# A vision tower's token rows re-tiled from 98 to 128 partitions, with the left-over rows gathered, on eight Trainium2 cores

## The chip, the cores and the metric

The kernel runs on all eight cores of one Trainium2 chip. Each core works on its own 16 of the 128 images and no core speaks to another. The metric is device time in microseconds of the slowest core, from the start of the program to its end; the median of three runs is given. Engines are named as in the profile: PE is TensorE, PEld its weight loads, DVE VectorE, ACT ScalarE, POOL GpSimd, and SP the engine whose queue issues every DMA here.

## The reference: what is computed

```
patches = (128 images, 196 patches of 16x16x3 = 768 numbers)
h1   = patches @ W.T + b + pos                                 # 196 tokens of width 192
xn   = layernorm(h1)
y    = mamba2(xn)          # in-projection to 902 columns, causal conv of 4 taps, selective scan
                           # of 6 heads, gate silu(z), RMS norm, out-projection to 192
y    = y * sigmoid(xn @ gate_w + gate_b) @ out_w + out_b
h2   = residual of the normed row + y
rl   = layernorm(h2) @ router_w                                # 3 routed experts, 2 are kept
out  = h2 + shared_expert(layernorm(h2)) + sum_e comb[e] * routed_expert_e(layernorm(h2))
       # expert(x) = (silu(x @ gate) * (x @ up)) @ down, inner width 384
```

## The kernel before, in words

A core takes its 16 images as eight groups of two, so a group has T = 392 tokens. Products with a precision need are made of f16 halves: a tensor is split into `hi` (a copy to f16 by ACT) and `lo` (the difference, by DVE or POOL), and three to five matmuls replace one.

A group passes four stages, EARLY (split of the patches), FRONT (embedding, first norm, in-projection, convolution), BACK (scan, out-projection, residual, second norm, router) and LATE (the experts, `f0` to `f12` with `h0` to `h11`, and the down products `d00` to `d31`). One turn of the loop holds FRONT of group t, BACK of t-1 and LATE of t-2. What each engine does in a turn, and in what order, is the hand-written list `ORDER`; every engine walks the same list and does its own part of each step, so the list sets the place of a step on every queue at once. Groups 0 to 2 are started by a list of their own, `PROLOGUE`, and the last 84 us by `EPILOGUE`. Engines meet through semaphores alone. Intermediate products share three PSUM banks, called `mix` in the profile, which the steps take in turn.

The token rows, where a row is a token and the 192 features lie along it, stand in `TILES` = 4 tiles of `H` = 98 partitions: `h1` (embedding), `rows1` and `rows2` (normed rows), `base` (residual), `h2`. `embed` (L1321) makes each tile with 18 matmuls; `moments` (L909) finds means and variances with one `bn_stats` for each tile and six small operations; `transposes` (L1342) turns a tile into columns; `out_rows` (L1502) makes the four tiles of the last projection with six matmuls each; `residual` (L1134) adds them up, after POOL has raised `rinv` to a power.

The output, in contrast, stands in tiles of 128 rows (`FULL` = 3 of them) with 8 rows left over for each group (`REST` = 8, `RESTS` = 64 over all groups). So `keep` (L448) moves `h2` into `acc` with seven DMAs for each group, cut where tiles of 98 and of 128 rows meet. The experts' left-over columns are split by small operations of their own, `resth_hi` (ACT, L784) and `resth_lo` (POOL, L584), twelve of each for each group, and are multiplied with the last group's down products.

SP walks the list too: `embed1` loads the next group's patches, `store` waits for the group's last down product and writes the output, `keep` waits for that store.

## Time and profile before

| | |
|---|---|
| median of three runs | 562.5 us (561.65 to 563.41) |
| the profiled execution, its own time | 561.46 us |
| its span on the slowest core, core 7 | 559.7 us |
| spans of the eight cores | 557.1 to 559.7 us |
| busy share of the span | PE 89%, DVE 85%, PEld 67%, ACT 64%, POOL 54% |
| granted TensorE clock, core 7 | mean 0.956 of full speed; 1.00 from 140 to 420 us |

The 1.8 us between the span and the execution's own time lie before the first and after the last instruction. The first list takes 178 us; then come five turns of 60 us each, and then the last list with 84 us. Matmuls are pipelined and a matmul's duration overlaps the next one's, so what PE can give is read from start to start of neighbouring matmuls, not from their durations. Likewise a DVE operation starts before the record of the one ahead has ended.

### The profile page before, as it was taken

How to read it: one execution, taken by the hardware profiler on the slowest of the kernel's cores; microseconds unless marked ns; L12 is line 12 of the kernel's file. 1: busy time of each engine (PE TensorE's matmuls, PEld its weight loads, DVE VectorE, ACT ScalarE, POOL GpSimd, SP SyncE). 2: the span in 40 equal slices, each digit the busy share in tenths (PEclk: the TensorE clock that was granted, in tenths of full speed). 3: DMA queues.
4: the chain of work that ended last, by engine and by line, in shares of the span. 5: the costliest groups of instructions: out<-in, count | busy, mean ns of one | idle time of the engine just before them, and what ended most of it. 6: DMA issues, size and time to landing. Idle time of an engine off the chain costs nothing. (4 is left out here: it accounts for less than half of the span.)

```text
span 559.7 us, 12693 instructions; the slowest of 8 cores (557.1 to 559.7 us)
## 1 busy us (share of the span) xinstructions
PE 499.2 (89%) x4437; PEld 374.2 (67%) x4437; DVE 474.0 (85%) x1233; ACT 359.0 (64%) x917; POOL 303.3 (54%) x350
## 2 busy tenths in 40 slices
PE   1867587899899999999899999999999999998985
PEld 1845354766578767967687767867787767675754
DVE  2669879889798999899998999899989999976553
ACT  2158387568664975686686867588567758745421
POOL 8557355324951785357743875376525554573332
PEclk9959669979999999999999999999999999998999
DMA  8654020000001200030003000220000000000100
GB/s 228 229 155 137 10 87 0 23 2 1 2 1 45 88 1 2 29 102 3 1 2 129 3 0 2 57 75 2 2 31 15 2 2 22 23 2 1 35 8 27
DMA packets 9736, 22.23 MB, mean 40 GB/s; under 512 B 1382, under 2 KB 4582, under 8 KB 9672
## 3 DMA queue, kind: packets, MB, share of 16 engines
q1 hardware_dynamic: 9672, 21.41, 12.2%
q8 instruction: 36, 0.59, 0.4%
q14 instruction: 28, 0.23, 0.1%
HBM read 16.59 MB, written 2.41 MB: 34 GB/s over the span
## 5 line engine op out<-in xcount | busy, mean ns | idle before, releaser
L584 POOL TENSOR_TENSOR resth_lo<-fh,resth_hi 128x8 f16<-128x8 f32 x96 | 33.9, 353 | 108.1 <-ACT fh_hi L785 107.6
L586 POOL TENSOR_TENSOR fh_lo<-fh,fh_hi 128x384 f16<-128x384 f32 x96 | 88.3, 920 | 0.0
L1573 PE MATMUL down<-down_hi,fh_hi 128*128 128x192 f16 x288 | 71.0, 247 | 8.1 <-DVE acc L1251 7.7
L1024 DVE SCALAR_TENSOR_TENSOR conv<-xpad,cols,conv 128x392 f32<-128x392 f32 x96 | 73.6, 769 | 2.5 <-issue 0.2
L1575 PE MATMUL down<-down_hi,fh_lo 128*128 128x192 f16 x288 | 70.8, 246 | 0.0
L1574 PE MATMUL down<-down_lo,fh_hi 128*128 128x192 f16 x288 | 70.8, 246 | 0.0
L1228 DVE SCALAR_TENSOR_TENSOR ft<-ft,gate 128x392 f32<-128x392 f32 x96 | 53.4, 556 | 14.8 <-ACT ft L777 14.6
L754 ACT ACTIVATE decay<-mix,ncum 98x196 f32<-98x196 f32 x96 | 40.8, 425 | 36.6 <-PE mix L1449 28.1
L777 ACT ACTIVATE ft<-gate 128x392 f32<-128x392 f32 x96 | 47.4, 493 | 20.6 <-PE gate L1556 20.6
L1237 DVE TENSOR_TENSOR fh<-ft,up 128x392 f32<-128x392 f32 x96 | 52.7, 549 | 1.1 <-PE up L1556 0.6
L785 ACT ACTIVATE fh_hi<-fh 128x384 f16<-128x384 f32 x96 | 49.4, 515 | 0.0
L1334 PE MATMUL mix<-tok_hi,pat_hi 128*98 128x192 f16 x192 | 36.1, 254 | 14.3 <-ACT pat_hi L612 11.5
L1085 DVE SCALAR_TENSOR_TENSOR wgt<-decay,gm 98x588 f32<-98x588 f32 x48 | 42.3, 893 | 2.1 <-ACT decay L755 2.0
L705 ACT ACTIVATE convt<-conv 128x392 f32<-128x392 f32 x32 | 16.9, 529 | 34.8 <-DVE conv L1024 34.8
L520 POOL TENSOR_TENSOR pat_lo<-patches,pat_hi 128x1176 f16<-128x1176 f32 x15 | 37.0, 2484 | 3.5 <-ACT pat_hi L612 3.3
L1573 PEld LDWEIGHTS down<-down_hi,fh_hi 128*128 128x128 f16 x288 | 28.1, 98 | 14.5 <-DVE acc L1251 9.3
L1251 DVE SCALAR_TENSOR_TENSOR acc<-down,comb,acc 128x192 f32<-128x192 f32 (+1 forms) x75 | 28.5, 410 | 10.1 <-PE down L1575 9.3
L1334 PE MATMUL mix<-tok_lo,pat_hi 128*98 128x192 f16 x192 | 36.1, 253 | 0.0
L530 POOL TENSOR_TENSOR roots<-roots_in,power 98x8 f32<-98x8 f32 x8 | 13.2, 1647 | 41.3 <-DVE roots_in L934 39.6
L784 ACT ACTIVATE resth_hi<-fh 128x8 f16<-128x8 f32 x96 | 19.9, 207 | 24.1 <-DVE fh L1237 15.5
L1334 PEld LDWEIGHTS mix<-tok_hi,pat_hi 128*98 128x98 f16 x192 | 24.7, 129 | 15.0 <-issue 14.8
L537 POOL TENSOR_TENSOR base<-base,rowc 98x768 f32<-98x768 f32 x8 | 15.7, 1964 | 33.0 <-ACT base L678 33.0
(301 smaller groups left out, 1790.0 us busy)
## 6 DMA issues: line engine op xcount, KB each, us to landing
patches<-in_patches SPq DMA_DIRECT2D x16, 588.0 KB, 5.7
out<-acc SPq DMA_DIRECT2D x8, 288.0 KB, 2.1
ft<-in_experts_gate SPq DMA_DIRECT2D x2, 384.0 KB, 3.7
fh<-in_experts_up SPq DMA_DIRECT2D x2, 384.0 KB, 3.4
acc<-h SPq DMA_DIRECT2D x8, 73.5 KB
conv<-in_tok_w SPq DMA_DIRECT2D x1, 576.0 KB, 3.9
y<-in_out_weights SPq DMA_DIRECT2D x1, 576.0 KB, 13.2
zb<-in_w SPq DMA_DIRECT2D x1, 547.0 KB, 10.4
```

Of the source, the lines that this page charges most:

```text
L586: gp.tensor_tensor(fh_lo[:, e % 2, k, :], fh[:, (t - 1) % 2, 0:MAIN], fh_hi[:, e % 2, k, :], ALU.subtract).then_inc(flo_ready.sem, 1)
L754: A(decay[:, h % 2, s, 0:TOKENS], ps[0:H, t0:t0 + TOKENS], ACT.Exp, bias=ncum[:, 2 * s, h:h + 1])
L777: A(ft[:, t % 2, :], gate_ps[t % 2][:, 0:T], ACT.Tanh, scale=0.5).then_inc(ft_ready.sem, 1)
L785: A(fh_hi[:, e % 2, k, :], fh[:, (t - 1) % 2, 0:MAIN], ACT.Copy).then_inc(fhi_ready.sem, 1)
L1024: ins = V.scalar_tensor_tensor(out, xpad[:, k, :, tap:tap + TOKENS], col["conv_w"][:, TAPS * k + tap:TAPS * k + tap + 1], out, ALU.mult, A ...
L1085: V.scalar_tensor_tensor(wgt[:, h, :, :].rearrange("p s n -> p (s n)"), decay[:, h % 2, :, :].rearrange("p s n -> p (s n)"), 1.0, gm[:, :, ...
L1228: V.scalar_tensor_tensor(ft[:, t % 2, :], ft[:, t % 2, :], 1.0, gate_ps[t % 2][:, 0:T], ALU.add, ALU.mult).then_inc(fg_ready.sem, 1)
L1237: V.tensor_tensor(fh[:, t % 2, :], ft[:, t % 2, :], up_ps[t % 2][:, 0:T], ALU.mult).then_inc(fh_ready.sem, 1)
L1334: M(out, hi[:, k, j * H:(j + 1) * H], w[:, k * MODEL:(k + 1) * MODEL], start=first, stop=False, skip_group_check=True)
L1573: M(out, hi, down_hi[:, w], start=(k == 0), stop=False, skip_group_check=True)
L1574: M(out, hi, down_lo[:, w], start=False, stop=False, skip_group_check=True)
L1575: ins = M(out, lo, down_hi[:, w], start=False, stop=(k == NF - 1), skip_group_check=True)
```

## The change

Token rows stand in the output's tiles of 128 rows from the embedding on, and the 8 left-over tokens of each group are gathered over all groups into one fourth tile of 64 rows. That fourth tile is embedded once, with group 0, from a DMA of its own; its columns go into every group's transposed xn; in the back and late stages it is handled with group 7 alone, whose `late_columns` are 448 where the other groups have 384. `keep` is one DMA. The small operations for the left-over columns go, and two copies take the 8 columns of `gated` out instead. `moments`, the softplus's end, `cum` and `combine` lose one or two small DVE operations each; `cum` reads PSUM in place of the copy `csum`. `ORDER`, `PROLOGUE` and `EPILOGUE` are written anew.

```diff
+ROWS = [128] * FULL + [RESTS]
-GATED = T + TOKENS
+B_FROM = 192
+B_WIDTH = T - B_FROM
+LAST = MAIN + RESTS
...
+        def late_columns(g):
+            return LAST if g == GROUPS - 1 else MAIN
...
-                for j, a, b, tile, row in moves:
-                    if tile == FULL:
-                        row = g * REST
-                    sp_eng.dma_start(acc[row:row + b - a, tile, :], h2[a:b, j, :]).then_inc(kept.sem, 16)
+                n = late_tiles(g)
+                sp_eng.dma_start(acc[:, 0:n, :], h2[:, 0:n, :]).then_inc(kept.sem, 16)
...
-            sp_eng.dma_start(rowc[:, :], D["row_constants"]).then_inc(s_rows, 16)
+            sp_eng.dma_start(rest_raw, D["rest_patches"]).then_inc(rest_in, 16)
             sp_eng.dma_start(cols[:, :], D["column_constants"]).then_inc(s_cols, 16)
...
+            sp_eng.dma_start(rowc[:, :], D["row_constants"]).then_inc(s_rows, 16)
+            sp_eng.dma_start(early[:, 2 * KP * RESTS:2 * KP * RESTS + 2 * MODEL], D["rest_constants"]).then_inc(s_rows, 16)
             sp_eng.dma_start(outw_raw, D["out_weights"]).then_inc(s_outw, 16)
...
-                gp.tensor_tensor(sq[:, 0, :], sq[:, 0, :], sq[:, 2, :], ALU.add).then_inc(sqsum_ready.sem, 1)
+                gp.tensor_tensor(sq_rest[:, rest_of(g)], sq[:, 0, MAIN:T], sq[:, 2, MAIN:T], ALU.add)
+                gp.tensor_tensor(sq[:, 0, 0:MAIN], sq[:, 0, 0:MAIN], sq[:, 2, 0:MAIN], ALU.add).then_inc(sqsum_ready.sem, 1)
...
-                    gp.tensor_tensor(resth_lo[:, t - 1, rest_of(g)], fh[:, (t - 1) % 2, MAIN:T], resth_hi[:, t - 1, rest_of(g)],
-                                     ALU.subtract)
-                    gp.tensor_tensor(fh_lo[:, e % 2, k, :], fh[:, (t - 1) % 2, 0:MAIN], fh_hi[:, e % 2, k, :],
+                    c = slice(0, late_columns(g))
+                    gp.tensor_tensor(fh_lo[:, e % 2, k, c], fh[:, (t - 1) % 2, c], fh_hi[:, e % 2, k, c],
...
-                for j in range(TILES):
+                for j in range(late_tiles(g)):
                     ins = A(rows2[:, j, :], h2[:, j, :], ACT.Identity, bias=small2[:, 4, j:j + 1], scale=roots2[:, j:j + 1])
...
+            def moments(src, stats, small, chain, new, tiles):
+                for j in range(new):
                     ins = V.bn_stats(stats[:, j, :], src[:, j, :])
...
-                V.tensor_tensor(small[:, 0, :], me, mo, ALU.add).then_inc(chain.mark(), 1)
-                V.tensor_tensor(small[:, 1, :], me, mo, ALU.subtract).then_inc(chain.mark(), 1)
-                V.tensor_tensor(small[:, 2, :], ve, vo, ALU.add).then_inc(chain.mark(), 1)
+                V.tensor_tensor(small[:, 0:2, :], stats[:, :, 1:3].rearrange("p j c -> p c j"),
+                                stats[:, :, 4:6].rearrange("p j c -> p c j"), ALU.add).then_inc(chain.mark(), 1)
+                V.tensor_tensor(small[:, 2, :], stats[:, :, 1], stats[:, :, 4], ALU.subtract).then_inc(chain.mark(), 1)
...
-                V.tensor_copy(flat, mix(u, g)[0:H, 0:TILES * HEADS]).then_inc(emptied.sem(u, g), 1)
+                flat = mix(u, g)[0:H, 0:TILES * HEADS]
...
-                for j in (2 * s, 2 * s + 1):
-                    out = mix(u, g)[0:H, (j % 2) * MODEL:(j % 2 + 1) * MODEL]
+                for j in (0, 1) if s == 0 else (2,):
+                    out = mix(u, g)[:, (j % 2) * MODEL:(j % 2 + 1) * MODEL]
...
+                    if src is rows1:
+                        t = MAIN - g * REST
+                        nc.tensor.transpose(mix(u, g)[0:width, t:t + RESTS], src[0:RESTS, FULL, c:c + width], ident[0:RESTS, 0:RESTS])
+                    for j in range(FULL if src is rows1 else late_tiles(g)):
...
-                out = gate_ps[t % 2][:, 0:T], up_ps[t % 2][:, 0:T]
+                out = gate_ps[t % 2][:, c], up_ps[t % 2][:, c]
```

The three lists are new throughout, so places say more than lines of them. The first place is SP's queue at the end of the program. `acc<-h` is the move of `h2` into `acc`, `out<-acc` the store. Before:

```order
L442 DMA out<-acc 128x576
L457 DMA acc<-h 98x192
L457 DMA acc<-h 30x192
L457 DMA acc<-h 68x192
L457 DMA acc<-h 60x192
L457 DMA acc<-h 38x192
L457 DMA acc<-h 90x192
L457 DMA acc<-h 8x192
L442 DMA out<-acc 128x576
L444 DMA out_rest<-acc 64x192
```

And now:

```order
L452 DMA out<-acc 128x576
L465 DMA acc<-h 128x576
L452 DMA out<-acc 128x576
L465 DMA acc<-h 128x768
L452 DMA out<-acc 128x576
L454 DMA out_rest<-acc 64x192
```

Seven moves behind the last but one store are now one, and it carries the fourth tile too.

The second place is DVE's queue in a turn, from the request of `rinv` to the second norm. `rinv_in` is what POOL raises to a power, `h<-mix,rinv,base` the residual, `conv` the convolution of the third column block. Before:

```order
L1131 TENSOR_SCALAR rinv_in<-mix 98x4
L1024 SCALAR_TENSOR_TENSOR conv<-xpad,cols,conv 128x392 x3
L1139 TENSOR_SCALAR rinv<-rinv 98x4
L1148 SCALAR_TENSOR_TENSOR h<-mix,rinv,base 98x192 x4
L1228 SCALAR_TENSOR_TENSOR ft<-ft,gate 128x392
L912 BN_STATS stats<-h 98x6 x4
L916 TENSOR_TENSOR small<-stats 98x4
L917 TENSOR_TENSOR small<-stats 98x4
L918 TENSOR_TENSOR small<-stats 98x4
L920 TENSOR_SCALAR small<-small 98x4
L921 TENSOR_TENSOR small<-small 98x4
L923 SCALAR_TENSOR_TENSOR small<-small 98x4
```

And now:

```order
L1056 SCALAR_TENSOR_TENSOR conv<-xpad,cols,conv 128x392 x3
L1164 TENSOR_SCALAR rinv_in<-mix 128x3
L1289 SCALAR_TENSOR_TENSOR acc<-down,comb,acc 128x192
L1076 SCALAR_TENSOR_TENSOR xs<-convt,conv 128x392
L1173 TENSOR_SCALAR rinv<-rinv 128x3
L1183 SCALAR_TENSOR_TENSOR h<-mix,rinv,base 128x192 x3
L1026 TENSOR_TENSOR dta<-dth,aneg 98x24
L948 BN_STATS stats<-h 128x6 x3
L952 TENSOR_TENSOR small<-stats 128x2x3
L954 TENSOR_TENSOR small<-stats 128x3
L956 TENSOR_TENSOR small<-small 128x3
L958 SCALAR_TENSOR_TENSOR small<-small 128x3
```

There is one tile less, two small operations are gone, and the three operations of the convolution stand ahead of the request of `rinv` instead of behind it.

The third place is DVE's queue where a turn begins; `h<-mix,rowc` adds the position rows to the embedding, `rs` belongs to the router's weights, `gm` to the scan. Before:

```order
L905 TENSOR_TENSOR h<-mix,rowc 98x384
L1202 TENSOR_TENSOR rs<-rs 128x3
L1203 TENSOR_TENSOR rs<-rs 128x3
L905 TENSOR_TENSOR h<-mix,rowc 98x384
L1205 TENSOR_TENSOR rs<-rs 128x3
L1206 TENSOR_TENSOR rs<-rs 128x3
L912 BN_STATS stats<-h 98x6 x4
```

And now:

```order
L937 TENSOR_TENSOR h<-mix,rowc 128x384
L1233 TENSOR_SCALAR rs<-rs 128x9
L937 TENSOR_TENSOR h<-mix,rowc 128x192
L1237 RECIPROCAL rs<-rs 128x9
L1240 TENSOR_TENSOR rs<-rs 128x3x2
L1094 TENSOR_TENSOR gm<-mix,causal 98x294
L948 BN_STATS stats<-h 128x6 x3
```

The second part of the embedding is one tile of 192 columns instead of two, and a `gm` stands between it and the statistics.

## Rows read from the trace of the kernel before

**Rows 1.** The page's section 1: busy time, share of the span, instructions.

```profile
PE 499.2 (89%) x4437; PEld 374.2 (67%) x4437; DVE 474.0 (85%) x1233; ACT 359.0 (64%) x917; POOL 303.3 (54%) x350
```

**Rows 2.** Busy time in two stretches: PE, PEld, DVE, ACT, POOL; clock, DMA.

```profile
295.90:355.90 60.00, 58.13 (x545) 44.26 (x544) 55.86 (x151) 43.36 (x113) 34.80 (x39) 1.00 0.10 32
476.00:559.70 83.70, 73.25 (x622) 51.68 (x620) 54.10 (x141) 37.08 (x109) 36.76 (x58) 0.97 0.05 16
```

**Rows 3.** Timeline of PE in that turn and one before: start, duration, operation.

```profile
282.75 0.28 PE L1391 MATMUL mix<-xa_hi,w1a_hi 128*64 128x196 f16 x2
282.85 0.25 PE L1391 MATMUL mix<-xa_hi,w1a_lo 128*64 128x196 f16 x2
...
295.38 0.25 PE L1334 MATMUL mix<-tok_hi,pat_hi 128*98 128x192 f16 x1
295.46 0.25 PE L1334 MATMUL mix<-tok_lo,pat_hi 128*98 128x192 f16 x1
...
306.82 0.49 PE L1439 MATMUL mix<-ident,xs 128*98 128x128 f32 x3
307.15 0.84 PE L1354 MATMUL mix<-ident,rows 98*128 98x98 f32 x8
307.82 0.33 PE L1552 MATMUL gate<-fa_hi,wga_hi 128*128 128x392 f16 x1
308.00 0.33 PE L1553 MATMUL gate<-fa_hi,wga_lo 128*128 128x392 f16 x1
308.16 0.33 PE L1554 MATMUL gate<-fa_lo,wga_hi 128*128 128x392 f16 x1
```

**Rows 4.** Timeline of DVE, the residual and the second norm.

```profile
338.86 1.39 DVE L1148 SCALAR_TENSOR_TENSOR h<-mix,rinv,base 98x192 f32<-98x192 f32 x4
340.17 0.55 DVE L1228 SCALAR_TENSOR_TENSOR ft<-ft,gate 128x392 f32<-128x392 f32 x1
340.64 1.13 DVE L912 BATCH_NORM_STATS2 stats<-h 98x6 f32<-98x192 f32 x4
341.81 0.17 DVE L916 TENSOR_TENSOR small<-stats 98x4 f32<-98x4 f32 x1
341.89 0.16 DVE L917 TENSOR_TENSOR small<-stats 98x4 f32<-98x4 f32 x1
```

**Rows 5.** Groups of DVE in that turn: busy, mean ns; idle before, releaser.

```profile
L1024 DVE SCALAR_TENSOR_TENSOR conv<-xpad,cols,conv 128x392 f32<-128x392 f32 x12 | 8.7, 726 | 0.3
L905 DVE TENSOR_TENSOR h<-mix,rowc 98x384 f32<-98x384 f32 x2 | 1.1, 532 | 1.4 <-PE mix L1340 1.4
L1251 DVE SCALAR_TENSOR_TENSOR acc<-down,acc 128x192 f32<-128x192 f32 x3 | 1.0, 345 | 0.0
L1006 DVE CAST cpt<-csum 98x24 bf16<-98x24 f32 x1 | 0.2, 177 | 0.0
L1001 DVE COPY csum<-mix 98x24 f32<-98x24 f32 x1 | 0.2, 172 | 0.0
```

**Rows 6.** The convolution's operations: ns min/median/max, first and last start.

```profile
L1024 DVE SCALAR_TENSOR_TENSOR conv<-xpad,cols,conv x96: 609/627/2059, 46.6 to 471.2; 128x392 f32<-128x392 f32 x96
```

**Rows 7.** POOL: one group of the turn, and one row of the timeline.

```profile
L584 POOL TENSOR_TENSOR resth_lo<-fh,resth_hi 128x8 f16<-128x8 f32 x12 | 4.5, 378 | 11.2 <-ACT fh_hi L785 11.1
...
336.97 1.33 POOL L572 TENSOR_TENSOR rinv<-rinv_in,power 98x4 f32<-98x4 f32 x1
```

**Rows 8.** SP's timeline near the end, and two waits from 440 us on.

```profile
527.71 5.49 SPq L457 DMA_DIRECT2D acc<-h  x7
DVE acc L1251 <- DMA acc<-h: 5.2, 1, 5.2
PE down L1573 <- DVE acc L1251: 5.4, 6, 2.0
```

**Rows 9.** The first 20 us: the window (last number GB/s) and ACT's timeline.

```profile
0.00:20.00 20.00, 6.54 (x46) 6.26 (x47) 8.40 (x14) 4.49 (x4) 13.86 (x29) 1.00 0.86 249
19.13 0.84 ACT L796 ACTIVATE down_hi<-ft 128x768 f16<-128x768 f32 x1 [7.75 <-DMA ft<-in_down]
```

400 lines of the change are left out of this document (227 added, 173 removed).

## The prediction

> **What bounds the kernel now.** The page's busy shares come first [rows 1]: no engine is full over the whole span, PE stands at 89% and DVE at 85%. A share over the span mixes three parts, so the windows are read next. In a turn of the loop, 60 us long, PE is busy 58.1 us and DVE 55.9 us, while ACT has 43.4 and POOL 34.8 [rows 2]. So two engines pace a turn together and two have 16 us or more to spare. The groups by line show how little they wait: the longest idle time of DVE in the turn is 1.4 us, in front of `h<-mix,rowc`, for PE's embedding [rows 5]. What a change is worth in the loop is what it takes from PE and from DVE, whichever lets go of less; what it takes from ACT and POOL is hidden behind them. In the last 84 us PE is busy 73.3 us, DVE only 54.1 [rows 2]: there PE and the chain of the experts count.
>
> PE's price for a matmul is read from start to start. With 192 columns it is 0.08 us (295.38 to 295.46), with 392 it is 0.16 [rows 3], so 0.42 ns a column, which is 2.4 GHz at the clock of 1.00 that the window grants. The number of weight columns does not enter: the embedding's tiles have 98 and still take 0.08. An f32 transpose costs by its columns, (307.82 - 307.15) / 8 = 0.084 us with 98, and (307.15 - 306.82) / 3 = 0.11 us with 128 [rows 3]. DVE's price for a small operation that does not wait for the one ahead is 0.08 us (341.81 to 341.89), though its record says 0.16 [rows 4].
>
> **PE in a turn.** The embedding has 54 matmuls for 72: 18 x 0.082 = 1.48 us less. `out_rows` had 24, or 1.97 us; now the first and third tile have six each, and the second has three and six halves of 64 weight columns, which PE runs in pairs. The pairs of 196 columns cost 0.10 us each (282.75 to 282.85) [rows 3], so 15 x 0.082 + 3 x 0.10 = 1.53: 0.44 less, and 0.2 less if the halves did not pair. The 120 gate and up matmuls lose 8 columns each: 0.40 less. The transposes go from 16 of 98 columns (1.34 us) to 12 of 128 and 2 of 64: 1.32 + 0.15 = 1.47, so 0.13 more. Sum: -2.2 us.
>
> **DVE in a turn.** The embedding's addition has 192 columns less, 532 - 345 ns from two operations of these sizes [rows 5]: -0.19. Two of eight `bn_stats` go at 1.13 / 4 = 0.28 each: -0.57. One of four residual operations goes at (340.17 - 338.86) / 4: -0.33 [rows 4]. Small operations at 0.08: two in each of two norms (-0.32), one in `combine`, one in the softplus, two for the left-over columns of the transposed norm (-0.32 together). The copy `csum` headed a chain, so it is worth 0.08 to 0.21; I take 0.15. The experts' 24 operations lose 8 columns at (532 - 345) / 192 = 0.97 ns: -0.19. Sum: -2.1 us.
>
> In `cum` four operations now read PSUM where they read SBUF. The copy from PSUM took 172 ns and the one behind it, from SBUF, 177 [rows 5], so I charge nothing. The Trainium skill (VectorE: DVE Perf Modes, the section on the TRN2 errata) has a PSUM source cost 120 cycles ahead of its elements and an SBUF source 58; by that the move would give back 0.26 us and eat up the copy's whole gain, for a DVE sum of -1.9 in place of -2.1. The two rows do not bear it out.
>
> **What is hidden.** POOL loses 12 `resth_lo` at 378 ns, 4.5 us of the turn [rows 7], and a quarter of `base`; it gains one small addition. ACT loses 12 `resth_hi` and three row operations and gains two small copies, one of which (in `glow`) waits for DVE. Both have the spare time above. If that cover were gone, ACT's copy would cost under 1 us a turn, since `ga` and `z1` stand behind it and PE's banks with them.
>
> **Two terms that the trace bounds only.** First, DVE's operations with two SBUF inputs are lengthened: a convolution step takes 609 to 627 ns mostly and up to 2,059 [rows 6], in the turn 726 on average [rows 5]. That is 12 x 0.10 = 1.2 us in this line, and POOL's work is the likely other party. POOL gets 14% less to do, so 0 to 1.2 us may come back a turn; I take -0.4. Second, DVE used to do three convolution steps, 1.9 us, while POOL answered `rinv` in 1.33 us [rows 7]. In the new order only one `acc` and one `xs`, about 0.8 us, lie between, so DVE waits 0.5 us, or 0.9 if PE's `ow0` behind `d11` comes later still; where PE is the late one it costs nothing. I take +0.2. Behind that wait stand the residual, the second norm and `t2a`.
>
> The Trainium skill (SBUF — State Buffer, the section on SBUF's two separate sides) says that VectorE and GpSimd share a pair of ports under a lock which one instruction holds to its end. By that rule alone all of the 1.2 us and as much on other lines hangs on POOL's share, which would make the first term up to -1.2; the rows show long and short records and not who held what.
>
> So a turn gets 2.2 + 0.2 = 2.3 to 2.4 us shorter by PE, by DVE 2.1 + 0.2 = 2.3. Five turns of 60 us at -2.3: -11.5.
>
> **The prologue.** Three embeddings give -4.4, the gathered rows' 18 matmuls take +1.5, two `out_rows` give -0.9, one group of experts -0.4: PE -4.2. DVE's parts of the same three groups add up to about -3.9. Against this, 450 KB more (the gathered patches, their constants, wider row constants) stand in SP's queue ahead of the first expert weights. ACT idled 7.75 us for these, and the queue moved 249 GB/s [rows 9]: +1.8. Net -2, between -5 and +2, since the list is new and this stretch is not full.
>
> **The epilogue.** Group 7 now has 448 expert columns for 392: 56 x 0.42 ns x 120 = +2.8. Group 6 gives -0.4. SP's seven moves took 5.49 us to issue [rows 8]; one leaves 4.7 us less, against the 5.2 us that DVE waited for them and the 2.0 us that PE then waited at most [rows 8]: -2.0. In the new list `d20` of group 7 stands ahead of `f11`, which hides one of PE's other waits for `acc`, (5.4 - 2.0) / 5 = 0.7: -0.7. `resth_lo` leaves the last chain: -0.2. Net -0.5, between -3 and +3.
>
> **The sum.** -11.5 - 2 - 0.5 = -14 us against the profiled execution's 561.5, its span of 559.7 and 1.8 around it: 547.5. The median of the runs is 1.0 higher, so 548.5 there, and I forecast 548.5.
>
> **The rivals.**
> - *More than the work (542 and below).* For it: DVE's lengthened operations, up to -1.2 a turn beyond what I took at most (-0.8 x 5 = -4), and a prologue at its lower bound (-3): 541. Against it: PE gives 2.2 a turn and no more, and a faster DVE then only waits for PE. 0.14.
> - *New waits eat part (555 to 560).* The wait for `rinv` at 0.9, the embedding waited for behind one small operation instead of two, a late prologue (+2) and tail (+3): -14 + 3.5 + 4 + 3.5 or so, 556 to 559. For it: all three lists are new and the old turn left PE under 2 us idle [rows 2]. 0.16.
> - *No change (561 to 564).* What 98-row tiles wasted was not time: the same work in fewer, fuller instructions paid back as waits. Against it: the start-to-start times above are those of back-to-back work. 0.04.
> - *Slower.* One mechanism: POOL's answer to `rinv`. DVE cannot go on to the residual without it; if a `fh_lo` or a sum of squares stands ahead of it on POOL in every turn, the answer takes 1.33 + 2 or 3 us instead of 1.33. From 14 / 5 = 2.8 us a turn beyond my 0.2 it decides; at 3.8 it gives 548.5 + 5 x 3.6 = 566. For it: the cover went from 1.9 to 0.8 us. Against it: in the new order on POOL `rinv` follows the sum that PE needed first, so nothing is ahead. 0.06.
> - The forecast, 543 to 554: 0.60.
>
> **How the numbers follow.** The forecast's own range is 543 to 554. For 8 in 10 I take 538 to 557: it holds the forecast, most of the first rival and over half of the second. A difference of 0.3%, 1.7 us, is about what can be told from none. Faster by more than that: 0.60 + 0.14 + 0.16 = 0.90; within it 0.04; slower 0.06.
>
> **What would show it.** A turn, from one `h<-mix,rowc` pair to the next, of 57.5 to 58 us where it was 60.0; PE still near 97% busy in it and DVE near 93%; 54 embedding matmuls 0.08 us apart with 128 weight columns; pairs of 64 in `out_rows` 0.08 to 0.10 apart; `rinv` with DVE idle about 0.5 us ahead of it; convolution steps with a mean nearer 627 ns; one issue and no wait of DVE for `acc<-h` near the end; a prologue of 176 us. It is wrong if the turn stays above 59 us, if DVE or PE shows a wait over 1 us in every turn that was not there, or if the prologue grows by more than the 2 us of DMA.

## The result

The changed kernel takes 556.0 us (median of four runs, 555.43 to 556.22) against 562.6 (561.65 to 563.41): ratio 0.9883, 95% interval 0.9866 to 0.9900, or -6.6 us. Forecast were -14: the direction was right, the size less than half of it. 556.0 lies inside the range of 538 to 557, near its slow end, among the cases of the second rival. Some executions of a kernel are some per cent longer, with a lower granted clock on the cores of one die or both; medians and traces are of the others.

Where the time went is read from the eight cores rather than from the slowest one. On each core the trace gives the start of DVE's first `h<-mix,rowc` of each group; the table has the median over the cores of the distances between these starts. "Turn 7" is the distance of `bs<-convt,conv` of group 7 from that of group 6, and "behind" is what follows that operation of group 7. The two kinds of marks overlap: `bs<-convt,conv` of group 6 comes ahead of the embedding of group 7, by 2.4 us before and by 1.3 in the changed kernel, so a row adds up to more than its end.

```
                     start  g0-1  g1-2  g2-3 | turn3 turn4 turn5 turn6 | turn7 behind | end
before               22.5   36.4  48.3  71.4 | 58.1  60.0  59.3  59.3  | 58.8  85.6   | 558.4
changed              21.8   36.3  47.7  74.0 | 57.5  57.5  57.5  57.5  | 57.5  86.8   | 552.5
old_prologue         21.3   37.1  47.3  71.6 | 57.3  57.5  57.5  57.5  | 57.5  86.8   | 551.4
split_late           21.4   36.5  47.8  76.5 | 57.5  57.5  57.5  57.5  | 57.5  86.9   | 555.2
no_rest_embed        20.5   36.7  47.8  73.6 | 57.8  57.5  57.8  57.1  | 58.2  86.8   | 552.5
filler               21.6   36.3  46.0  75.0 | 57.5  57.5  57.5  57.5  | 57.5  86.9   | 552.2
filler2              21.2   35.5  46.0  74.2 | 57.5  57.5  57.5  57.5  | 57.5  86.9   | 550.5
before_filler        22.3   34.4  48.3  71.4 | 58.1  60.0  59.3  59.7  | 58.8  85.6   | 557.2
old_prologue_filler  21.2   36.4  47.3  72.5 | 57.3  57.5  57.5  57.5  | 57.5  86.8   | 551.0
hybrid_filler        21.3   35.7  49.3  71.7 | 57.3  57.5  57.5  57.5  | 57.5  86.8   | 551.3
old_lists            21.5   37.1  47.0  72.2 | 61.3  61.3  61.3  61.3  | 61.3  87.3   | 570.5
before_new_lists     22.3   36.2  50.7  78.5 | 68.1  68.5  68.4  68.7  | 64.4  87.2   | 610.6
old_lists_thin_pool  21.4   37.2  46.9  72.8 | 57.7  57.6  57.7  57.7  | 57.9  86.9   | 551.7
before_thin_pool     22.1   36.4  48.3  71.3 | 56.8  58.7  58.2  57.9  | 57.9  84.9   | 551.6
thin_pool            21.6   36.5  47.0  74.1 | 57.0  56.6  57.0  57.0  | 57.0  86.0   | 548.6
before_small_ops     22.4   36.6  47.8  71.3 | 59.0  60.1  60.2  60.1  | 61.6  84.6   | 561.0
pe_plus              21.3   36.4  46.5  74.3 | 58.4  58.4  58.4  58.4  | 58.4  86.9   | 555.8
dve_plus             21.5   36.6  47.3  75.0 | 59.0  59.0  59.0  59.0  | 58.3  86.8   | 560.7
tail_384             21.5   36.5  47.7  74.0 | 57.5  57.5  57.5  57.5  | 57.5  83.4   | 549.0
keep_seven           21.4   36.5  47.8  74.0 | 59.6  57.5  57.5  58.4  | 57.5  87.4   | 557.0
```

From before to changed: the start up to the fourth embedding +1.2 (178.3 to 179.5 us, forecast -2), five turns 295.5 to 287.5, -8.0 (forecast -11.5), the part behind +1.2 (forecast -0.5). With one kind of mark throughout, `bs<-convt,conv` of groups 2 and 7, the first two are +1.4 and -7.8. The end itself moved by 5.9 at the median core, as medians do not add up exactly.

The prologue's parts also differ between kernels that do the same there. pe_plus has the changed kernel's work up to the third embedding and reaches it at 104.1 us, the changed kernel at 105.6, tail_384 and keep_seven at 105.3 and 105.5 (medians of the cores). A difference of 1.5 us or less in the prologue is therefore not told apart from none.

### The profile page after: what moved, and what is told of

It reads as the page before. It is cut to its first block, busy times and chain, and to the rows that moved or that the text cites. A ratio compares the mean times of both kernels' runs of the same rounds, so it can differ in the third digit from the quotient of the medians.

```text
span 554.3 us, 12044 instructions; the slowest of 8 cores (551.3 to 554.3 us)
## 1 busy us (share of the span) xinstructions
PE 498.4 (90%) x4272; PEld 359.9 (65%) x4272; DVE 461.1 (83%) x1142; ACT 348.5 (63%) x801; POOL 270.0 (49%) x262
## 4 chain that ended last, share of the span: by engine, by line
PE 44%; DVE 33%; issue 11%; POOL 6%; ACT 5%; DVEq 1%; POOLq 0%; ACTq 0%
DVE conv L1056 5%; PE mix L1372 3%; DVE ft L1265 3%; DVE fh L1275 3%; DVE acc L1289 3%; PE down L1637 3%; DVE wgt L1117 2%; DVE sp L1018 2%; PE down L1639 2%; PE down L1638 2%; PE gate L1617 2%; PE mix L1405 2%; PE mix L1515 2%; PE mix L1378 2%; PE gate L1621 2%
## 5 line engine op out<-in xcount | busy, mean ns | idle before, releaser
L604 POOL TENSOR_TENSOR fh_lo<-fh,fh_hi 128x384 f16<-128x384 f32 (+1 forms) x96 | 94.6, 988 | 88.4 <-ACT fh_hi L813 88.1
L806 ACT ACTIVATE ft<-gate 128x384 f32<-128x384 f32 (+1 forms) x96 | 47.3, 494 | 48.8 <-PE gate L1621 48.3
L1637 PE MATMUL down<-down_hi,fh_hi 128*128 128x192 f16 (+1 forms) x300 | 74.1, 247 | 3.4 <-DVE acc L1289 1.9
L1639 PE MATMUL down<-down_hi,fh_lo 128*128 128x192 f16 (+1 forms) x300 | 73.8, 246 | 0.0
L1638 PE MATMUL down<-down_lo,fh_hi 128*128 128x192 f16 (+1 forms) x300 | 73.8, 246 | 0.0
L1265 DVE SCALAR_TENSOR_TENSOR ft<-ft,gate 128x384 f32<-128x384 f32 (+1 forms) x96 | 53.3, 555 | 18.6 <-ACT ft L806 18.3
L813 ACT ACTIVATE fh_hi<-fh 128x384 f16<-128x384 f32 (+1 forms) x96 | 50.6, 527 | 18.7 <-DVE fh L1275 16.5
L1275 DVE TENSOR_TENSOR fh<-ft,up 128x384 f32<-128x384 f32 (+1 forms) x96 | 53.3, 556 | 1.8
L532 POOL TENSOR_TENSOR pat_lo<-patches,pat_hi 128x1152 f16<-128x1152 f32 x15 | 36.3, 2439 | 3.3 <-ACT pat_hi L630 2.7
L783 ACT ACTIVATE decay<-mix,ncum 98x98 f32<-98x98 f32 x96 | 32.9, 342 | 0.0
```

The costliest lines, as they stand in the source:

```text
L604: gp.tensor_tensor(fh_lo[:, e % 2, k, c], fh[:, (t - 1) % 2, c], fh_hi[:, e % 2, k, c], ALU.subtract).then_inc(flo_ready.sem, 1)
L806: A(ft[:, t % 2, c], gate_ps[t % 2][:, c], ACT.Tanh, scale=0.5).then_inc(ft_ready.sem, 1)
L813: A(fh_hi[:, e % 2, k, c], fh[:, (t - 1) % 2, c], ACT.Copy).then_inc(fhi_ready.sem, 1)
L1265: V.scalar_tensor_tensor(ft[:, t % 2, c], ft[:, t % 2, c], 1.0, gate_ps[t % 2][:, c], ALU.add, ALU.mult).then_inc(fg_ready.sem, 1)
L1275: V.tensor_tensor(fh[:, t % 2, c], ft[:, t % 2, c], up_ps[t % 2][:, c], ALU.mult).then_inc(fh_ready.sem, 1)
L1637: M(out, hi, down_hi[:, w], start=(k == 0), stop=False, skip_group_check=True)
```

## The profile after

Section 1 of the changed kernel's page [rows 1]:

```profile
PE 498.4 (90%) x4272; PEld 359.9 (65%) x4272; DVE 461.1 (83%) x1142; ACT 348.5 (63%) x801; POOL 270.0 (49%) x262
```

PE runs 165 recorded matmuls fewer and is busy only 0.8 us less. The windows tell where: a turn of the loop, the last stretch, and the four stretches up to the fourth embedding, all of core 6 (columns as in [rows 2]):

```profile
296.30:353.80 57.50, 56.80 (x522) 42.06 (x520) 52.91 (x139) 41.67 (x99) 29.79 (x29) 1.00 0.10 32
467.20:554.30 87.10, 78.27 (x651) 53.98 (x649) 61.20 (x141) 39.35 (x95) 35.58 (x36) 1.00 0.06 20
0.00:21.80 21.80, 8.34 (x64) 7.50 (x65) 9.63 (x15) 5.33 (x6) 15.69 (x30) 1.00 0.85 251
21.80:58.40 36.60, 25.43 (x170) 18.79 (x167) 27.89 (x59) 21.35 (x38) 21.50 (x14) 0.75 0.57 152
58.40:107.20 48.80, 38.54 (x271) 25.76 (x272) 36.32 (x82) 29.67 (x69) 23.54 (x18) 0.73 0.10 31
107.20:181.30 74.10, 65.37 (x558) 45.77 (x557) 62.63 (x162) 47.69 (x112) 29.61 (x30) 0.93 0.02 5
```

And the same three stretches between embeddings in the kernel before, core 7:

```profile
20.10:58.30 38.20, 28.18 (x217) 22.78 (x214) 29.44 (x57) 21.64 (x38) 25.92 (x15) 0.78 0.49 147
58.30:106.20 47.90, 36.62 (x284) 25.92 (x285) 40.94 (x105) 31.38 (x72) 23.03 (x15) 0.79 0.09 30
106.20:177.70 71.50, 64.29 (x585) 47.45 (x583) 62.09 (x170) 47.84 (x125) 33.73 (x40) 0.95 0.02 8
```

In the turn PE went from 97 to 99% busy and DVE from 93 to 92%, where 97 and 93 were forecast. In the prologue PE has fewer matmuls in every stretch and a lower granted clock in every one: it is busy 2.8 us less in the first stretch, but 1.9 and 1.1 us more in the other two. If each recorded matmul is weighed with its median start-to-start time in the loop, an estimate, PE's work up to the fourth embedding fell by 3 to 6 us, depending on how the matmuls are sorted, and the time to it rose by 1.2.

The parts of a turn, DVE first: the stretch around `rinv`, its groups [rows 4, 5] and the convolution's durations [rows 6].

```profile
337.20 0.15 DVE L1164 TENSOR_SCALAR rinv_in<-mix 128x3 f32<-128x3 f32 x1
...
337.59 0.56 DVE L1076 SCALAR_TENSOR_TENSOR xs<-convt,conv 128x392 f32<-128x392 f32 x1
338.32 0.17 DVE L1173 TENSOR_SCALAR rinv<-rinv 128x3 f32<-128x3 f32 x1 [0.17 <-POOL rinv L590]
338.53 1.07 DVE L1183 SCALAR_TENSOR_TENSOR h<-mix,rinv,base 128x192 f32<-128x192 f32 x3
```

```profile
L1056 DVE SCALAR_TENSOR_TENSOR conv<-xpad,cols,conv 128x392 f32<-128x392 f32 x12 | 8.0, 669 | 0.3
...
L937 DVE TENSOR_TENSOR h<-mix,rowc 128x384 f32<-128x384 f32 (+1 forms) x3 | 1.5, 487 | 0.2
...
L1038 DVE CAST cpt<-mix 98x24 bf16<-98x24 f32 x1 | 0.2, 173 | 0.0
```

```profile
L1056 DVE SCALAR_TENSOR_TENSOR conv<-xpad,cols,conv x96: 611/627/1884, 50.0 to 466.2; 128x392 f32<-128x392 f32 x96
```

The wait for `rinv` is 0.17 us where 0.5 was forecast, as POOL answers in 0.86 us for 1.33 [rows 7]:

```profile
337.43 0.86 POOL L590 TENSOR_TENSOR rinv<-rinv_in,power 128x3 f32<-128x3 f32 x1 [2.81 <-DVE rinv_in L1164]
```

Only 0.16 us of this is the column less. In before_new_lists, where DVE runs no convolution step beside it, POOL needs 1.02 us for the same 98 x 4 numbers; in old_lists, where DVE runs three, it needs 1.17 for 128 x 3. The other 0.31 is the order's: DVE's convolution lengthened POOL's operation as well. DVE's 1.4 us of idle time ahead of `h<-mix,rowc` [rows 5] is down to 0.2. Then PE [rows 3]: the embedding, and the halves of 64 weight columns in `out_rows`.

```profile
295.02 0.25 PE L1372 MATMUL mix<-tok_hi,pat_hi 128*128 128x192 f16 x1
295.11 0.25 PE L1372 MATMUL mix<-tok_lo,pat_hi 128*128 128x192 f16 x1
...
337.02 0.27 PE L1581 MATMUL mix<-outw_hi,gated_hi 128*64 128x192 f16 x2
337.13 0.25 PE L1581 MATMUL mix<-outw_lo,gated_hi 128*64 128x192 f16 x2
```

The matmuls with 128 weight columns are 0.08 to 0.09 us apart, the pairs 0.08 to 0.11. The transposes of xn are dearer than forecast:

```profile
308.36 0.27 PE L1402 MATMUL mix<-ident,rows 64*128 64x64 f32 x1
308.57 0.55 PE L1405 MATMUL mix<-ident,rows 128*128 128x128 f32 x3
309.04 0.24 PE L1402 MATMUL mix<-ident,rows 64*64 64x64 f32 x1
309.22 0.52 PE L1405 MATMUL mix<-ident,rows 128*64 128x128 f32 x3
309.67 0.55 PE L1515 MATMUL mix<-wgt,xdt 98*64 98x196 f32 x4
```

These eight take 1.31 us (308.36 to 309.67). The eight of 98 columns took 0.67 (307.15 to 307.82 in [rows 3]), and by the prediction's prices the new ones would take 6 x 0.11 + 0.15 = 0.81. The two with 64 rows take 0.21 and 0.18 us from start to start, and each three with 128 rows 0.47 and 0.45, where 0.33 was reckoned.

Near the end [rows 8], SP's timeline and PE's waits from 440 us on:

```profile
523.49 0.47 SPq L465 DMA_DIRECT2D acc<-h  x1
```

```profile
PE down L1637 <- DVE acc L1289: 1.0, 2, 0.8
```

The move is one issue, and of PE's 5.4 us of waiting for `acc` 1.0 is left.

## Experiments: the lists and the tiles

**old_lists.** The changed kernel with the lists of before.

```diff
-ORDER, PROLOGUE, EPILOGUE = ...   # the new ones
+ORDER, PROLOGUE, EPILOGUE = ...   # those of before, comb10 dropped
```

> The changed kernel with all three lists of before (comb10 dropped). It splits the gain into tiles and order. Theory L: the loop is bound by PE's work, so turns stay at 57.5 to 57.8 us under either order, and the prologue gives the third group's embedding pair at 175 to 178: 550 to 553 us. Rival, the new ORDER is what lets PE fill the turn: with the old one the new shape leaves waits, turns take 58.5 us or more and the whole 557 or more. For the end, from the store of group 5 on, both lists are expected within 1 us of 87.

577.7 us, ratio to before 1.0279 (1.0261 to 1.0297). Every turn takes 61.3 us: the rival holds, and further than it was put. With less work for PE and for DVE the turn is longer than in the kernel before, and the change without its new lists would have been slower by 15 us.

**before_new_lists.** The mirror: tiles of 98 rows, new lists, comb10 behind comb9.

> The kernel before, its tiles of 98 rows and all its operations kept, with the three new lists (comb10 put behind comb9, since its combine has eleven steps). The mirror of the last run. Theory L: the new prologue costs 3 to 5 us in this kernel too, so the embedding pair of group 3 comes at 181 to 183 us and the whole takes 565 to 568 against 562.6. Theory D: the list does not matter, the pair stays at 177 to 179 and the time at 561 to 564. A turn stays at 60 us if the order in the loop is worth nothing; under 59 would say that the gain of the loop was the order's.

614.5 us, ratio 1.0931 (1.0912 to 1.0950), a turn of 68.5. Neither expectation held: the new order is bad for the old tiles by 9 us a turn. Of the four combinations of tiles and lists the two mixed ones are slow, and the forecast had priced the lists at +0.2 us a turn.

```profile
325.70:394.10 68.40, 61.58 (x547) 46.16 (x546) 60.53 (x151) 43.95 (x114) 32.20 (x40) 0.95 0.09 28
```

```profile
L1205 DVE TENSOR_TENSOR rs<-rs 128x3 f32<-128x3 f32 x1 | 2.4, 2385 | 0.0
```

DVE is busy 60.5 us of this turn for 55.9, and one operation on 128 x 3 numbers, 0.15 us long where it is shortest, takes 2.39 beside POOL's split of the patches. The granted clock is 0.95 for 1.00: it falls to 0.52 from 385 to 390 us, and in the 5 us ahead PE is busy for 2.7. No run separates what the two cost.

Why the old order costs the new tiles so much stands in its windows, its groups and one stretch of DVE's and POOL's timelines:

```profile
305.40:366.70 61.30, 57.08 (x523) 42.30 (x521) 57.07 (x140) 40.91 (x98) 30.84 (x28) 1.00 0.09 30
```

```profile
L1057 DVE SCALAR_TENSOR_TENSOR conv<-xpad,cols,conv 128x392 f32<-128x392 f32 x12 | 10.3, 858 | 0.3
...
L1000 DVE TENSOR_SCALAR sp<-dt_raw 98x24 f32<-98x24 f32 x1 | 1.0, 1048 | 0.0
```

```profile
335.97 3.04 DVE L1057 SCALAR_TENSOR_TENSOR conv<-xpad,cols,conv 128x392 f32<-128x392 f32 x3
```

```profile
335.11 0.91 POOL L605 TENSOR_TENSOR fh_lo<-fh,fh_hi 128x384 f16<-128x384 f32 x1 [0.15 <-ACT fh_hi L814]
335.98 2.60 POOL L577 TENSOR_TENSOR y_lo<-y,y_hi 128x392 f16<-128x392 f32 x2
```

DVE is busy 57.1 us in a turn where the changed kernel has 52.9, with the same operations. Three convolution steps that take 1.9 us alone take 3.0 beside two long operations of POOL, and one softplus operation on 24 columns takes 1.05 us. Added up over a turn of the slowest core, DVE's operations take 8.5 us more than the shortest of their kind in the kernel before, 6.7 in the changed one, 11.1 in old_lists and 12.2 in before_new_lists, 93 to 95% of it in operations that POOL overlaps. Sorted by how much of a convolution step lies beside POOL's work, the 96 of a core read so:

```
              beside POOL for under 1/8      for over 5/8 of its time
before        38 steps, 609 to 628 ns        42 steps, mean 0.95 us
changed       70 steps, 612 to 628 ns        20 steps, mean 1.02 us
old_lists     43 steps, 610 to 628 ns        51 steps, mean 1.06 us
```

None without POOL beside it is lengthened. All 62 steps over 640 ns in these three kernels end 0.42 to 0.43 us behind the end of a POOL operation that ran beside them: they went on when POOL had ended. The new order lays 70 of 96 where POOL is idle, the old one 38 or 43. In before_new_lists it is 78 of 96, and there other operations than the convolution's are the long ones.

**old_lists_thin_pool.** POOL's work taken away in that kernel, the instructions and their waits left.

```diff
-c = slice(0, late_columns(g))
+c = slice(0, late_columns(g)) if g in (0, GROUPS - 1) else slice(0, 8)
```

> The changed kernel with all three lists of before, as in the run old_lists, and the experts' lo halves of groups 1 to 6 on POOL computed for 8 columns instead of 384 (the rest of them is left out; their instructions, waits and places stay). With the old lists a turn took 61.3 us, DVE's convolution step 857 ns on average where the changed kernel has 668, and its softplus steps 446 for 276. Theory S, DVE's operations are lengthened while POOL works, and the old order lays POOL's work over DVE's: with 9 us a turn less on POOL the convolution step falls to 620 to 700 ns and the turn to 57.5 to 59 us. Rival, the turn is long through waits between PE and the others alone (4.2 us of PE's idle time against 0.8): the turn stays at 61 us.

557.6 us, the turn is 57.7 us instead of 61.3, the convolution step:

```profile
L1057 DVE SCALAR_TENSOR_TENSOR conv<-xpad,cols,conv 128x392 f32<-128x392 f32 x12 | 9.1, 761 | 0.3
```

Theory S holds for the turn; the step itself fell less than expected (761 ns, not 620 to 700): POOL's other work stays, 22.1 us of it in a turn. PE waited for no `fh_lo` in the turn of old_lists, so it is not an earlier answer of POOL that PE gained by; DVE is busy 52.7 us for 57.1. Nine microseconds of POOL, idle for half of the turn, were worth 3.6 us.

**before_thin_pool.** The same edit in the kernel before.

> The kernel before with the experts' lo halves of groups 1 to 6 on POOL computed for 8 columns instead of 384 (the rest of them is left out). It prices how far DVE's lengthened operations bounded the turn of before. Theory S: DVE's convolution step falls from 726 ns to under 660 and the turn from 60.1 us to 58.5 to 59.3, where PE's 56.2 us of back-to-back work and its waits end it. Rival, PE alone bound the old turn: it stays at 59.8 to 60.2.

557.2 us, ratio 0.9895 (0.9862 to 0.9929); turns of 58.7, 58.2 and 57.9 for 60.0, 59.3 and 59.3. The convolution step has a mean of 668 ns in three of these four turns and 724 in the other, where the kernel before has 738 and 782 on most of its cores, and DVE is busy 53.1 to 54.7 us for 55.2 to 56.4. Theory S holds, its step at 668 instead of under 660: 1.1 to 1.4 us of the old turn were DVE beside POOL.

**thin_pool.** The same edit in the changed kernel.

> The changed kernel with the experts' lo halves of groups 1 to 6 on POOL computed for 8 columns instead of 384 (the rest of them is left out), as was done to the kernel before (59.3 to 58.2 us a turn at the median core) and to the changed one with the old lists (61.3 to 57.7). It asks what POOL's work still costs in the new order. If the new order has laid POOL's work where DVE does not suffer, and PE's 54.5 us of work with its waits set the turn, it stays at 57.0 to 57.5 us. Rival, DVE's lengthened operations still pace the turn, since 1.1 us more on DVE made it 1.5 us longer: it falls to 56.5 us or less.

552.8 us; the turn falls from 57.5 to 57.0, PE being busy 56.5 of it. The expectation holds at its edge: in the new order these nine microseconds of POOL cost 0.5 us a turn, though DVE is busy 51.5 us for 52.9.

**pe_plus and dve_plus.** More work on one engine.

```diff
+for _ in range(12 if s == 0 and g > 2 else 0):
+    M(mix(u, g)[:, 0:MODEL], hi[:, 0, 0:128], tok_hi[:, 0:MODEL], start=True, stop=True, ...)
```
```diff
+for n in range(4 if new == FULL and tiles == TILES else 0):
+    ...
+    ins = V.bn_stats(scratch[:, len(spare) - 1, :], src[:, n % FULL, :])
```

> The changed kernel with 12 more matmuls of 192 columns ahead of the embedding in every turn from group 3 on, 12 x 0.082 = 0.98 us of PE's work, whose result is overwritten. If PE's work is the bound of a turn, a turn goes from 57.5 to 58.5 us and the five turns cost 5 us: 560 to 561.5 us. Rival, DVE or a chain is the bound and PE has slack: the turn stays under 57.8.

> The changed kernel with four more bn_stats of 192 columns on DVE in each first norm from group 1 on, into a buffer nobody reads: 4 x 0.28 = 1.1 us of DVE's work a turn. The mirror of the run with 12 more matmuls, which made a turn 0.9 us longer for 0.98 us of PE's work. If PE alone sets the turn, DVE has 57.5 less 53 us of busy time to take it from and the turn stays within 0.3 us of 57.5. Rival, the two pace the turn together, as the prediction has it: the turn goes to 58.2 us or more.

559.8 and 565.7 us. The turn goes to 58.4 (+0.9 for 0.98 of PE) and to 59.0 (+1.5 for 1.1 of DVE). The second price is not that of the work alone: the `bn_stats` also moved where DVE and POOL meet, the convolution step went from 669 to 728 ns, and DVE is busy 1.7 us more. Both engines pace the turn, as the prediction's first part had it, although DVE shows some 5 us of idle time in it. The added `bn_stats` stand in the chain from the embedding to the first norm, and PE idles 2.0 us in that turn for 0.8; that the chain is what carries them over to PE is argued, not shown.

**before_small_ops.** One part of the change alone.

```diff
-V.tensor_tensor(small[:, 0, :], me, mo, ALU.add)
-V.tensor_tensor(small[:, 1, :], me, mo, ALU.subtract)
-V.tensor_tensor(small[:, 2, :], ve, vo, ALU.add)
+V.tensor_tensor(small[:, 0:2, :], stats[:, :, 1:3], stats[:, :, 4:6], ALU.add)
+V.tensor_tensor(small[:, 2, :], stats[:, :, 1], stats[:, :, 4], ALU.subtract)
...
```

> One part of the change alone: the kernel before, tiles of 98 rows and its three lists kept, with the shorter norms, softplus end and combine of the changed kernel (two operations fewer in each norm, one in softplus and one or two in combine; comb10 dropped). By my prices this takes 0.4 to 0.6 us from DVE in a turn. Theory A, DVE is part of the bound of the old turn: turns go from 60.1 to 59.5 us and the whole to 559 to 560.5 us against 562.6. Theory B, where POOL and DVE work at once decides more than the work's sum: the turn moves by up to 1 us in either direction, shorter or longer.

565.5 us, ratio 1.0061 (1.0039 to 1.0083): slower, with 59.0 to 60.2 us a turn. DVE has six or seven small operations less in a turn and still is busy 56.2 us in most turns, for 55.2 to 56.4. Theory B holds; half a microsecond a turn of DVE's work was not to be had in the old order. That it is the meetings of DVE and POOL that moved is argued, not tested.

## Experiments: the prologue

**old_prologue.**

> The changed kernel with the PROLOGUE of before (its comb10 steps dropped, since combine has ten steps now); ORDER and EPILOGUE stay new. In the traces the turns came out at 57.5 us as forecast, but the stretch up to the pair of embedding additions of group 3 grew from 177.7 to 181.3 us where I had it shrink by 2. Theory L, the new list is at fault: its order puts PE behind DVE's dta and POOL's y, and with the old order the pair stands at 175 to 178 us and the whole takes 550 to 552.5 us against 556.0 of the changed kernel. Theory D, the stretch is bound by loads and by chains between engines, and by a clock that is granted at half level where PE waits, so that less PE work in it buys nothing whatever the order: the pair stays at 180 to 182 and the time within 1.5 us of 556.

555.2 us, ratio to before 0.9876 (0.9859 to 0.9894), and the fourth embedding at 178.3 at the median core: 1.2 earlier than in the changed kernel, and where the kernel before has it. The new list loses 2.4 us behind the third embedding: 74.0 for 71.6, with no core of the old list over 73.5 and none of the new one under 73.6. Ahead of the third it wins about 1. Theory L's times came neither for the pair (175 to 178) nor for the whole (up to 552.5); theory D's time of within 1.5 us of 556 did. The list is worth 1.2 us at most of the 3.2 that are missing, less than the spread named above.

**split_late.** One step moved.

```diff
-... keep@1 split@3 conv0@2 f7@0 h7@0 oa@1 f8@0 gate@1 glow@1 ob@1 ...
+... keep@1 conv0@2 f7@0 h7@0 oa@1 f8@0 gate@1 glow@1 ob@1 split@3 ...
```

> The changed kernel with one step of its PROLOGUE moved: split@3, whose two halves keep POOL for 5 us ahead of the sum of squares of group 1, now stands behind ob@1. In the trace of the changed kernel PE waits 3.1 us for that sum (154.7 to 157.7 us) and is granted half the clock right behind it. Theory W, single waits of the new list are what the prologue lost: the wait goes, and the embedding pair of group 3 comes 2 to 4 us earlier than 181.3, the whole takes 552 to 554 us. Theory D, chains bound the stretch: another wait takes its place, and the time stays within 1 us of 556.

558.3 us, 2.3 us slower. The wait for POOL's sum went, and these came, on PE between 154 and 165 us: 1.3, 1.8 and 1.9 us. The longest wait of the stretch was not its price. Theory D's other wait came, though the time did not stay within its 1 us.

**no_rest_embed.**

> The changed kernel without the embedding of the gathered rows: their load of patches, the split on ACT and POOL and the 18 matmuls are left out, and their h1 is the position alone (their outputs are not computed). It prices the term of 1.8 us for the DMA and 1.5 for the matmuls. Theory D, the start is bound by the load and by what hangs on it: the first embedding addition comes 1 to 1.7 us earlier (20.1 to 20.8 for 21.8), and the pair of group 3 and the end come 1.5 to 3 us earlier, 553 to 554.5 us. Theory L: what is gained at the start is swallowed by later waits in the list, and the time stays within 1 us of 556.

555.5 us, ratio 0.9880 (0.9857 to 0.9904): within 0.6 us of the changed kernel. The first embedding comes 1.3 us earlier (20.5 for 21.8; the other kernels with this start have 21.2 to 21.8), the fourth 0.9 earlier (178.6), and at the end nothing is left of it at the median core. It went as theory L expected. The run takes the split, the 18 matmuls and the load away together, so it prices them as one.

**filler.** Matmuls where PE idles.

```diff
+for _ in range(FILL.get((name, g), 0)):
+    M(gate_ps[1][:, 0:2 * MODEL], tok_hi[:, 0:128], tok_hi[:, 0:2 * MODEL], start=True, stop=True, ...)
```

> The changed kernel with idle-time matmuls added on PE in the prologue, 127 products of 384 columns into a bank that nobody reads, ahead of the seven longest waits (38 of them while PE waits 12 us for the first patches, 19 ahead of the first transposes, 22 and 20 around the running sums of group 0, the rest ahead of three shorter waits). Nothing is left out. Theory C, the half clock that follows PE's waits is what the prologue pays: the granted clock from 20 to 107 us rises from 0.74 to 0.95 or more, and the embedding pair of group 3 comes 3 us or more earlier than 181.3. Theory D, chains of ACT and DVE and the loads bound it: the clock rises but the pair moves by less than 1.5 us, or comes later, since the added matmuls stand in the way.

557.7 us: no faster than the changed kernel, although the clock of the second stretch rose from 0.73 to 0.97. And **filler2**, with 20 for 38 of them ahead of the first embedding:

> The changed kernel with the idle-time matmuls of the run filler, but 20 instead of 38 ahead of the first embedding, since there the first addition came 1.2 us late (23.0 us for 21.8); nothing is left out. In that run the stretch from the second to the third embedding took 45.1 us for 48.8, with a clock of 0.97 for 0.73, and the next took 75.6 for 74.1. Theory C: the first addition is back at 21.8 to 22.2, the pair of group 3 comes at 178.5 to 179.5 and the time is 553 to 555 us. Theory D: what the clock gives is a wait elsewhere, and the time stays within 1 us of 556.

554.5 us, ratio to before 0.9864 (0.9841 to 0.9888), together with old_prologue_filler below the fastest of the kernels here that leave nothing out; its interval overlaps that of the changed kernel, and its median core ends at 550.5 for 552.5. Its windows:

```profile
21.30:58.50 37.20, 34.38 (x206) 22.82 (x206) 28.81 (x59) 21.78 (x38) 21.53 (x14) 0.77 0.52 149
58.50:104.60 46.10, 37.91 (x310) 25.98 (x309) 36.99 (x82) 29.71 (x69) 23.57 (x18) 0.93 0.10 34
```

With 39 more matmuls in 46.1 us PE is busy as long as in the changed kernel's 48.8 (37.9 and 38.5 us): the clock is 0.93 for 0.73. The fourth embedding comes 2.0 us earlier (177.5), half a microsecond beyond the spread of such numbers: the half clock costs some 2 us of the prologue.

**before_filler.**

> The kernel before with the same kind of idle-time matmuls in its prologue, 99 products of 384 columns ahead of the first embedding, the first transposes, the second embedding, the first transposed x, the running sums and the first out-projection. Nothing is left out. Before, its clock was 0.78 and 0.79 in the two stretches from the first to the third embedding, the changed kernel had 0.75 and 0.73 there. Theory C, the half clock behind PE's waits is a price that both kernels pay and the changed one pays more of: the clock rises to 0.9 or more, and the kernel gets 1 to 2.5 us faster than 562.2, less than the 1.5 to 2.4 of the changed one or as much. Rival, the old list hides the half clock behind DVE: within 0.7 us of 562.2.

561.3 us, ratio 0.9982 (0.9965 to 0.9999), the fourth embedding at 176.8 for 178.3. Theory C holds for both kernels, by times near the spread: the one before pays 1.5 us, the changed one 2.0. So the clock explains 0.5 us of the difference or nothing, not 3.2.

**old_prologue_filler and hybrid_filler.** Can the gains be added?

> The changed kernel with the PROLOGUE of before and idle-time matmuls in it (97 products of 384 columns ahead of its five longest waits). The old list alone gave 0.8 us, with the pair of group 3 at 180.0 for 181.3, and the added matmuls in the new list 1.5, with the pair at 178.9. If the two lose their time in different places the gains add: the pair at 177 to 178 and 553 to 554 us. If both lose it in one chain, the time is that of the better one, 554.5 to 555.5.

> The changed kernel with its own PROLOGUE up to the embedding of group 2, behind that the steps that are left in the order of before, and the idle-time matmuls of filler2. Over the medians of the eight cores the new list takes 74.0 us from the third embedding to the fourth, the old one 71.6, while the new one with idle-time matmuls takes 35.5 and 46.0 in the two stretches ahead for 37.1 and 47.3. If the stretches add, the embedding pair of group 3 comes at 174.5 to 176 us (177.5 in filler2, 178.3 with the old list) and the time is 551.5 to 553.5 us, faster than both kernels and all runs that leave nothing out. Rival: the new stretches are short because they push work behind the third embedding, so that the third one takes 74 us again: 554 to 555.5.

554.7 and 555.5 us; the fourth embedding at 178.1 and 178.4. They do not add. The hybrid keeps the 35.7, loses the gain of the second stretch (49.3) and has 71.7 in the third. Work that one order does early another does late.

## Experiments: the end

**tail_384.**

> The changed kernel with the experts of group 7 computed for 384 columns in place of 448: the gathered rows' experts are left out and their down products read other rows' columns. It prices the term of 2.8 us (64 x 0.42 ns x 120 matmuls are 3.2 us here). If PE's work bounds the end, the stretch from the embedding of group 7 to the end goes from 143.0 to 139.5 to 140.5 us and the time to 552.5 to 553.5. Rival, the end is bound by the chain from PE over ACT and DVE to PE again, whose operations lose 64 of 448 columns too: 141.5 or more is left if none of it is PE's, and 139 or less if both count.

552.1 us, 3.9 less than the changed kernel; from the embedding of group 7 to the end 139.7 for 143.1, -3.4 where 3.2 is PE's part for 64 columns. ACT, DVE and POOL lose these columns too, but it came at PE's price. The term of +2.8 for 56 columns holds.

**keep_seven.** One move cut into seven.

```diff
-sp_eng.dma_start(acc[:, 0:n, :], h2[:, 0:n, :]).then_inc(kept.sem, 16)
+...
+for j, cuts in enumerate(quarters if g == GROUPS - 1 else thirds):
+    for a, b in cuts:
+        sp_eng.dma_start(acc[a:b, j, :], h2[a:b, j, :]).then_inc(kept.sem, 16)
```

> The changed kernel with its one move of h2 into acc cut into seven in every group, as the kernel before had it. It prices the term of 2.0 us at the end. SP took 5.5 us to issue seven moves before. If the term holds, the store of the end comes 1.5 to 2.5 us later and the time is 557.5 to 558.5; nothing changes in the loop (57.5 us a turn), where DVE waits for the moves nowhere. Rival, the new EPILOGUE puts keep@7 where nothing waits for it: the time stays within 0.5 us of 556.

562.1 us, 6.1 more than the changed kernel (its profiled execution 561.1), where 2 were expected and only at the end. At the median core the end takes 0.6 us more; 3.8 us are lost in the loop, most of it in the first turn and the fourth. SP's timeline of the first turn, and then ACT's, show it:

```profile
182.15 4.62 SPq L468 DMA_DIRECT2D acc<-h  x7
186.82 1.06 SPq L447 DMA_DIRECT2D patches<-in_patches  x2
```

```profile
192.42 1.16 ACT L633 ACTIVATE pat_hi<-patches 128x1152 f16<-128x1152 f32 x1 [2.35 <-DMA patches<-in_patches]
```

The same on SP in the changed kernel:

```profile
183.59 0.47 SPq L465 DMA_DIRECT2D acc<-h  x1
184.10 1.09 SPq L447 DMA_DIRECT2D patches<-in_patches  x2
```

`keep` stands ahead of the next patches' load on SP. With seven issues the load starts 7.1 us behind the first embedding addition (186.8 less 179.7) instead of 2.8, ACT waits 2.35 us for it in the middle of its queue, and DVE up to 3.1 us for ACT. Seven issues take 4.6 to 5.2 us in every turn; why two of the five turns pay for them and the others do not was not resolved.

## Why the prediction was right and wrong

- **The turn: right in its length.** 57.5 to 58 was forecast and 57.5 came, on every core in every turn. The start-to-start times of the embedding and the experts are as priced. pe_plus shows PE's work passing into time at 0.9 to 1. This is in part luck, as the next point shows: the base was put too high and so was the gain.
- **Five turns at -2.3: wrong, -8.0 for -11.5.** Two steps failed. One is the base, "five turns of 60 us": 60.0 was read from one turn of the slowest core and multiplied. The cores have 58.1, 60.0, 59.3, 59.3 and 58.8 us in the five turns, 295.5 in all for 300, a mean of 59.1; a turn got 1.6 us shorter on average and not 2.3. The other is a term of PE's sum, the transposes at +0.13. They cost about +0.6: the eight of xn went from 0.67 to 1.31 us, the six behind the second norm stayed at 0.68. With this PE's sum is -1.7 instead of -2.2; weighing all recorded matmuls of a turn gives -1.5 (56.6 to 55.1 us, an estimate). That is close to what a turn gained; that PE alone carried it is argued, not shown.
- **The port.** -0.4 a turn for POOL's share, between 0 and -1.2, was right in kind, too small, and wrong in what moves it: not that POOL has 14% less to do, but where the order lays it. DVE's lengthening over a turn fell by 1.8 us (8.5 to 6.7), and its busy time by 3.0 in all (55.86 to 52.91). Most of that was not time, since PE gave 1.5 to 1.7: in thin_pool another 1.4 us of DVE give 0.5. Taking 9 us of POOL out was worth 1.1 to 1.4 us a turn before, 3.6 with the old lists on new tiles, 0.5 now. The Trainium skill (SBUF — State Buffer, the section on SBUF's two separate sides) calls the pair of ports an exclusive lock held for the whole instruction. This trace agrees: a step takes 623 ns without POOL beside it and never over 628, around 1.0 us with it, and every long one ends 0.42 to 0.43 us behind POOL's operation.
- **`cum` from PSUM: right.** `cpt<-mix` takes 173 ns from PSUM, `cpt<-csum` took 177 from SBUF [rows 5], and the chain lost its first link, 0.2 us. The 120 and 58 cycles of the Trainium skill (VectorE: DVE Perf Modes, the section on the TRN2 errata) would make 0.06 us more for each, an estimate from that page, and no row here shows them. (By the prediction's own 0.26 us for four the DVE sum would have been -1.8, not its -1.9.)
- **`rinv`: right that it waits, smaller than put.** 0.17 us for 0.5, since POOL's answer is 0.47 us shorter: 0.16 by the column less and 0.31 because no convolution step lies beside it. The rival that ends slower is out.
- **The prologue: wrong, +1.2 for -2.** The step that failed is "PE -4.2" as a price in time. PE's work did fall, by 3 to 6 us (an estimate), but nothing of it was time. Of its DMA term of +1.8, 1.3 at most are real (no_rest_embed, 20.5 for 21.8), yet the first embedding comes 0.7 us earlier than before, whose median start is 22.5 us and not the 20.1 of its slowest core. Of the 3.2 that are missing the new list may have 1.2 us and the clock 0.5, both within the spread; the larger part stays open. split_late, no_rest_embed and the hybrid show that single waits, single loads and single stretches do not carry it.
- **The end: wrong, +1.2 for -0.5.** +2.8 holds (tail_384). The step that failed is -2.0 for the one move, which is worth 0.6 (keep_seven): DVE's wait of 5.2 us and PE's waits of 5.4 are gone, 4.4 of PE's at that, but that time did not come off the end. Part of this number is the border: the new lists put work behind the mark that stood ahead of it.
- **What the sum left out.** The lists were charged with two waits. They carry the result: without them the change costs 15 us. And the one move, priced at nothing in the loop, is worth 3.8 us there under the new lists, since it stands ahead of the patches' load on the same queue. What it is worth under the old ones no run shows.

The second rival, new waits that eat part (555 to 560), gave the right number from the wrong causes: neither its `rinv` wait nor a late embedding came, only its prologue and its end.

## What to carry to other kernels

Read a turn's length from every turn and every core before it is multiplied. An order written out by hand fits the durations it was made for, not least which DVE and POOL operations meet: a change of shapes and its order are priced together or not at all. A sum over many matmuls wants a start-to-start time for each new shape, the odd ones too. Work taken from the fullest engine is time only where that engine is the bound, 0.9 to 1 in this loop and none in this prologue; and a DMA step is priced by what stands behind it on its queue.
